# A graph layer on eight cores: half of the adjacency scan loaded first, and every engine's order rewritten

## The diff under test

The two first scan pieces are loaded ahead of weight and own `x`, and the share of them that VectorE sweeps changes from 11, 9, 8, 10 tiles of the four pieces to 4, 10, 14, 10. The one-hot tiles `in_lane` are laid out so that each matmul's 32 columns are contiguous, and they are made and multiplied in two halves of 14 tiles. The rounding of the weight's second half (`clip(1)`) moves from GpSimd to VectorE, `normalise(1)`, `(4)` and `(6)` move from GpSimd to ScalarE and `normalise(3)`, `(7)` and `(10)` are on GpSimd. The call order is new on every engine, as is the number of `keep_awake` matmuls.

```diff
-BY_DVE = (11, 9, 8, 10)
+BY_DVE = (4, 10, 14, 10)
...
-    in_lane = sb("in_lane", [P, PARTS, LANES, SCAN], F16)
+    in_lane = sb("in_lane", [P, PARTS, SCAN, LANES], F16)
...
         def load():
+            load_scan(0)
+            load_scan(1)
             load_weight(0)
             load_weight(1)
             load_x(0)
             load_x(1)
-            load_scan(0)
-            load_scan(1)
             load_scan(2)
             load_scan(3)
-            sp.dma_start(adj_in[:, :, :], own_adj[:, :, :]).then_inc(adj_landed, 16)
+            load_adj()
...
-        def indices(n):
-            pe.wait_ge(lanes_ready, n + 1)
-            for t in range(SCAN):
-                mm = pe.matmul(index_ps[n], in_lane[:, n, :, t], node_in_turn[:, n, :, t], start=(t == 0),
+        def indices(n, part):
+            pe.wait_ge(nodes_ready, n + 1)
+            pe.wait_ge(lanes_ready, 2 * n + part + 1)
+            for t in range(part * (SCAN // 2), (part + 1) * (SCAN // 2)):
+                mm = pe.matmul(index_ps[n], in_lane[:, n, t, :], node_in_turn[:, n, :, t], start=(t == 0),
                                stop=(t == SCAN - 1))
...
-        pe.wait_ge(w_landed[1], 16)
-        keep_awake(pe, 8)
-        w_sum_all()
-        keep_awake(pe, 12)
-        transposes(0)
-        keep_awake(pe, 4)
-        transposes(1)
-        keep_awake(pe, 14)
+        pe.wait_ge(scan_landed[0], 16)
+        keep_awake(pe, 13)
         bases(0)
         keep_awake(pe, 8)
-        indices(0)
-        keep_awake(pe, 4)
+        indices(0, 0)
+        keep_awake(pe, 13)
+        w_sum_all()
+        indices(0, 1)
+        keep_awake(pe, 11)
+        transposes(0)
+        transposes(1)
+        keep_awake(pe, 8)
         transposes(2)
         transposes(3)
+        keep_awake(pe, 4)
         products(0)
+        keep_awake(pe, 3)
+        bases(1)
         products(1)
-        keep_awake(pe, 6)
-        bases(1)
-        keep_awake(pe, 2)
         products(2)
+        keep_awake(pe, 1)
+        indices(1, 0)
+        indices(1, 1)
         products(3)
-        indices(1)
-        keep_awake(pe, 3)
...
-        def lanes_of(n, placed):
+        def lanes_of(n, part, placed):
+            half = SCAN // 2
+            wide, tiles = [P, half, LANES], slice(n * SCAN + part * half, n * SCAN + (part + 1) * half)
             dve.wait_ge(tables_ready, 4)
             dve.wait_ge(dve_step, placed)
-            dve.tensor_tensor(in_lane[:, n], across(place_lane, n, LANES), lane_n[:, :, :], ALU.is_equal)
+            dve.tensor_tensor(in_lane[:, n, part * half:(part + 1) * half, :], lane_n[:, :].unsqueeze(1).to_broadcast(wide),
+                              place_lane[:, tiles].unsqueeze(2).to_broadcast(wide), ALU.is_equal).then_inc(lanes_ready, 1)
...
         invert_scalars()
-        statistics(0)
-        aggregate(0)
-        statistics(1)
-        statistics(2)
-        statistics(3)
-        aggregate(1)
-        aggregate(2)
-        w_variance()
-        aggregate(3)
-        coefficients(0)
+        last_sweep = sweep(1)
         last_sweep = sweep(0)
-        w_coefficients()
-        coefficients(1)
-        last_sweep = sweep(1)
         find(0, last_sweep)
         counted_at = count_found(0)
         place_found(0, counted_at)
         placed = split_places(0)
+        total_found(0)
+        lanes_of(0, 0, placed)
         turned_at0 = turns_of(0, placed)
-        lanes_of(0, placed)
         nodes_of(0, turned_at0)
+        lanes_of(0, 1, placed)
+        statistics(0)
+        statistics(1)
+        aggregate(0)
+        aggregate(1)
+        statistics(2)
+        statistics(3)
+        w_variance()
+        aggregate(2)
+        aggregate(3)
+        coefficients(0)
+        w_coefficients()
+        coefficients(1)
+        index_of(0)
         last_sweep = sweep(2)
-        index_of(0)
+        clip(1)
         last_sweep = sweep(3)
...
         normalise(0)
-        normalise(1)
+        normalise(3)
         normalise(2)
         clip(0)
-        clip(1)
-        normalise(3)
         gather(0)
```

More of the change, by code:

```diff
@@ L196, in fast_program @@
     byte_top = sb("byte_top", [P, 1])
-    lane_n, turn_n = sb("lane_n", [P, LANES, SCAN], I16), sb("turn_n", [P, TURNS * FILLED, SCAN], I16)
+    lane_n, turn_n = sb("lane_n", [P, LANES], I16), sb("turn_n", [P, TURNS * FILLED, SCAN], I16)
     node_i, node = sb("node_i", [P, SCAN], I32), sb("node", [P, SCAN], F16)
@@ L224, in fast_program @@
     w_seen_sem, w_summed, w_var_ready, w_sd_ready = sem("w_seen"), sem("w_summed"), sem("w_var"), sem("w_sd")
-    w_coef_ready, w_scaled, wq_ready = sem("w_coef"), sem("w_scaled"), sem("wq_ready")
+    w_coef_ready, w_scaled, wq_ready = sem("w_coef"), sem("w_scaled"), [sem(f"wq_ready{h}") for h in range(2)]
     rpar_ready, coef_set = sem("rpar_ready"), sem("coef_set")
@@ L233, in fast_program @@
     counts_ready, base_ready, base_read = sem("counts"), sem("base"), sem("base_read")
-    lanes_ready, index_made, index_ready = sem("lanes"), sem("index_made"), sem("index_ready")
+    nodes_ready, lanes_ready, index_made, index_ready = sem("nodes"), sem("lanes"), sem("index_made"), sem("index_ready")
     over_ready, over_summed = sem("over_ready"), sem("over_summed")
@@ L291, in load_weight, with load_adj @@
             sp.dma_start(w_sb[:, chunks, :], weight[:, chunks, :]).then_inc(w_landed[h], 16)
+        def load_adj():
+            sp.dma_start(adj_in[:, :, :], own_adj[:, :, :]).then_inc(adj_landed, 16)
         def store(g):
@@ L331, in products @@
                 if i == 0 and c % 2 == 0:
-                    pe.wait_ge(wq_ready, c // 2 + 1)
+                    pe.wait_ge(wq_ready[c // 2], 1)
                 mm = pe.matmul(psum[:, I_BANK + i % 2, :], xqT[:, p % 2, i % 2 * FT + c, :], wq[:, c, :],
@@ L365, in bases @@
                       stop=True).then_inc(base_ready, 1)
-        def indices(n):
-            pe.wait_ge(lanes_ready, n + 1)
-            for t in range(SCAN):
-                mm = pe.matmul(index_ps[n], in_lane[:, n, :, t], node_in_turn[:, n, :, t], start=(t == 0),
+        def indices(n, part):
[3 more added lines that the diff above has]
+                mm = pe.matmul(index_ps[n], in_lane[:, n, t, :], node_in_turn[:, n, :, t], start=(t == 0),
                                stop=(t == SCAN - 1))
-            mm.then_inc(index_made, 1)
+            if part == 1:
+                mm.then_inc(index_made, 1)
         def spread_scalars():
@@ L403, in tensor_fast @@
+        transposes(0)
+        transposes(1)
+        keep_awake(pe, 8)
         transposes(2)
         transposes(3)
+        keep_awake(pe, 4)
         products(0)
+        keep_awake(pe, 3)
+        bases(1)
         products(1)
-        keep_awake(pe, 6)
-        bases(1)
-        keep_awake(pe, 2)
         products(2)
+        keep_awake(pe, 1)
+        indices(1, 0)
+        indices(1, 1)
         products(3)
-        indices(1)
-        keep_awake(pe, 3)
-        sums(1, 3, hi)
+        sums(0, 0, hi)
@@ L415, in tensor_fast @@
+        sums(1, 0, lo)
+        sums(0, 0, lo)
+        sums(0, 2, lo)
+        sums(0, 1, hi)
+        sums(1, 2, lo)
+        sums(0, 2, hi)
+        sums(1, 1, lo)
+        sums(0, 3, hi)
+        sums(1, 3, lo)
+        sums(1, 3, hi)
+        sums(3, 1, hi)
+        sums(3, 2, hi)
+        sums(1, 1, hi)
+        sums(2, 2, hi)
+        sums(2, 3, hi)
+        sums(0, 1, lo)
+        sums(2, 1, hi)
         sums(1, 0, hi)
+        sums(2, 0, hi)
         sums(0, 3, lo)
-        sums(1, 2, hi)
@@ L418, in tensor_fast @@
[L418 to L434, removed]
         transposes(4)
         transposes(5)
-        sums(3, 1, hi)
-        sums(2, 1, lo)
@@ L439, in tensor_fast @@
-        sums(0, 1, hi)
-        sums(2, 3, lo)
+        sums(3, 0, hi)
+        sums(1, 2, hi)
+        sums(3, 3, hi)
         sums(3, 0, lo)
         sums(3, 1, lo)
-        sums(3, 2, lo)
[L444 to L454, removed]
+        sums(2, 3, lo)
+        products(4)
+        transposes(6)
@@ L455, in tensor_fast @@
+        transposes(7)
+        sums(2, 1, lo)
+        products(5)
+        sums(2, 0, lo)
+        sums(2, 2, lo)
+        sums(3, 2, lo)
         products(6)
@@ L458, in tensor_fast @@
         sums(4, 0, lo)
+        sums(5, 0, lo)
+        sums(5, 1, lo)
         transposes(8)
-        sums(5, 0, hi)
+        sums(5, 1, hi)
         transposes(9)
-        sums(5, 1, hi)
-        sums(4, 1, lo)
+        sums(7, 0, lo)
         sums(6, 0, lo)
         sums(6, 0, hi)
+        sums(5, 0, hi)
+        sums(7, 1, hi)
+        sums(6, 1, lo)
         sums(7, 0, hi)
-        sums(7, 0, lo)
-        sums(7, 1, hi)
         products(8)
         transposes(10)
+        sums(7, 1, lo)
         transposes(11)
         products(9)
-        sums(7, 1, lo)
+        sums(4, 1, lo)
+        sums(4, 1, hi)
         sums(6, 1, hi)
-        sums(6, 1, lo)
         products(10)
         products(11)
+        sums(9, 3, lo)
         flag_sum()
+        sums(9, 2, hi)
```

(80 more changed lines are left out.)

## The computation

```python
def layernorm(x): m = mean(x); v = var(x); return (x - m) / sqrt(v + 1e-5)

h = maximum(layernorm(x), 0)                       # x: 4096 x 512
w = (weight - mean(weight)) / std(weight)          # weight: 512 x 512
wq = round(abs(clip(w / wgt_alpha, -1, 1)) * 7) / 7 * sign(w) * wgt_alpha
xq = round(minimum(h / act_alpha, 1) * 15) / 15 * act_alpha
s = relu(xq @ wq)                                  # "support"
sq = round(minimum(s / act_alpha2, 1) * 15) / 15 * act_alpha2
x = x + adj @ sq                                   # adj: 4096 x 4096, about 1 in 2000 entries is not zero
h = maximum(layernorm(x), 0)
x = x + L1(h)                                      # attention layer; with mask only on the diagonal it returns h
```

## Where the time went without the edit

| what | value |
|---|---|
| time, median of 3 runs | 69.21 us (68.96 to 69.90) |
| the profiled execution's own time | 69.24 us |
| its span, slowest core (all cores) | 67.4 us (63.7 to 67.4) |
| granted TensorE clock, mean by core | 0.903 to 0.955 |

### One profiled run, no edit

The page is one execution under the profiler, slowest core; times in us unless marked ns, Lnnn a source line. Parts: engine busy times, 40 slices in busy tenths (PEclk is TensorE's granted clock), DMA queues, the critical chain, the costliest instruction groups (busy, mean ns, idle before and its releaser), DMA issues.

```text
span 67.4 us, 1053 instructions; the slowest of 8 cores (63.7 to 67.4 us)
## 1 busy us (share of the span) xinstructions
PE 47.0 (70%) x289; PEld 27.3 (40%) x289; DVE 44.9 (67%) x126; ACT 38.7 (57%) x88; POOL 26.9 (40%) x51
## 2 busy tenths in 40 slices
PE   0300919906997199999899999999999999900000
PEld 0200508505774198337395426444546434300000
DVE  2600005999766949503969897699999999699600
ACT  1707980068999920089760275899799957711000
POOL 5988500017559104864004897610906000680000
PEclk9999999999999955559999999999999999996555
DMA  0999899999999710388820473782000000004750
GB/s 0 282 326 185 153 387 396 369 284 328 303 355 354 265 68 5 55 226 295 248 114 0 91 219 157 201 215 61 0 0 0 0 0 0 0 15 169 277 181 10
DMA packets 2523, 11.11 MB, mean 165 GB/s; under 512 B 338, under 2 KB 338, under 8 KB 2130
## 3 DMA queue, kind: packets, MB, share of 16 engines
q1 hardware_dynamic: 1872, 7.87, 36.4%
q0 software_dynamic: 640, 3.15, 16.0%
q10 hardware_dynamic: 2, 0.00, 0.0%
HBM read 9.96 MB, written 1.05 MB: 163 GB/s over the span
## 4 chain that ended last, share of the span: by engine, by line
PE 40%; DVE 31%; DMA 14%; issue 6%; SPq 1%; POOL 1%; ACT 1%; DVEq 0%; POOLq 0%
DMA x_in<-own_x 14%; PE psum L333 13%; DVE x_bn L634 9%; PE psum L352 9%; PE psum L312 8%; PE psum L370 6%; PE psum L322 4%; DVE lo L656 3%; DVE x L769 2%; DVE o_bn L774 2%; DVE in_lane L721 2%; DVE x_lin L645 2%; DVE place L696 1%; DVE x_mv L638 1%; SPq L291 1%
## 5 line engine op out<-in xcount | busy, mean ns | idle before, releaser
L312 PE MATMUL psum<-ones,ident 128*128 128x256 f16 x61 | 12.3, 371 | 3.5 <-DMA w_sb<-weight 3.5
L333 PE MATMUL psum<-wq,xqT 128*128 128x512 f16 x48 | 13.2, 422 | 0.0
L920 POOL DMA_INDIRECT late_in<-nodes,index x8 | 8.1, 1013 | 10.8 <-DVE index L732 9.3
L509 ACT ACTIVATE sr<-psum,sc 128x512 uint16<-128x512 f32 x12 | 8.1, 685 | 6.5 <-PE psum L333 6.4
L352 PE MATMUL psum<-support,lo 128*128 128x512 f16 x32 | 10.4, 380 | 0.1
L312 PEld LDWEIGHTS psum<-ones,ident 128*128 128x128 f16 x61 | 7.7, 135 | 6.4 <-DMA w_sb<-weight 3.6
L352 PE MATMUL psum<-support,hi 128*128 128x512 f16 x32 | 10.2, 379 | 0.0
L634 DVE BATCH_NORM_STATS2 x_bn<-x_in 128x6 f32<-128x512 f32 x4 | 2.6, 682 | 7.4 <-DMA x_in<-own_x 7.4
L333 PEld LDWEIGHTS psum<-wq,xqT 128*128 128x128 f16 x48 | 4.9, 107 | 6.0 <-issue 1.6
L501 ACT ACTIVATE xqT<-psum,byte_top 128x1024 f16<-128x1024 f16 x6 | 6.6, 1108 | 1.2 <-PE psum L322 1.1
L910 POOL TENSOR_SCALAR zq<-late_in,x_lin 128x512 uint8<-128x512 f32 x5 | 5.0, 1003 | 5.6 <-issue 4.9
(11 more groups left out here) (98 smaller groups left out, 75.0 us busy)
## 6 DMA issues: line engine op xcount, KB each, us to landing
scan<-adj_scan SPq DMA_DIRECT2D x2, 1024.0 KB, 14.0
scan<-adj_scan SPq DMA_DIRECT2D x2, 768.0 KB, 16.0
w_sb<-weight SPq DMA_DIRECT2D x2, 512.0 KB, 5.0
x_in<-own_x SPq DMA_DIRECT2D x2, 512.0 KB, 9.7
adj_in<-own_adj SPq DMA_DIRECT2D x1, 1024.0 KB, 19.9
out<-res SPq DMA_DIRECT2D x4, 256.0 KB, 2.8
late_in<-nodes,index POOLq DMA_INDIRECT x8, 5.0
par_row<-scalars ACTq DMA_DIRECT2D x1, 0.0 KB
```

Source lines behind the costliest of these rows:

```text
L312: pe.matmul(keep_ps, ident[:, :], ones[:, :].bitcast(F16), start=True, stop=True)
L333: mm = pe.matmul(psum[:, I_BANK + i % 2, :], xqT[:, p % 2, i % 2 * FT + c, :], wq[:, c, :], start=(c == 0), stop=(c == FT - 1))
L509: act.activation(sr[:, p % 2, i % 2, :], psum[:, I_BANK + i % 2, :], ACT.Relu, scale=sup_coef).then_inc(sr_ready, 1)
L920: pool.indirect_dma_start(late_in[:, k, :], None, nodes[k // FILLED][:, :], bass.IndirectOffsetOnAxis(ap=index[:, k:k + 1], axis=0)).then_ ...
```

## Forecast, written ahead of the run

TensorE was taken to bound the kernel once both index lists stand. Gains of 3.5 us (clock), 0.5 us (index tiles) and 1 us (waits), less 1 us for VectorE, gave 4 us: 65.2 us, range 62.5 to 68.6.

## On the chip

The kernel now needs 4.0% less time.

The changed kernel takes 66.35 us (median of 4 runs, 65.91 to 66.60) against 69.08 us for the kernel before (4 runs). The ratio is 0.960, with an interval of 0.952 to 0.967: 4% faster. In some executions the cores of one die run behind the others (in all five with the old load order); the ratios leave such executions out where others remain, so a ratio can differ a little from the quotient of the two medians, and from the profiled executions of four of the experiments, which were of this kind, it is mainly distances between two events on the same core that are used.

The account below looks back on a forecast made before the run.

Parts of the forecast that it names:

- The bound: TensorE bounds the kernel once both index lists stand, busy 9.60 of 9.8 then 12.14 of 12.2 us; start this block earlier.
- The way to a slower kernel that was named: TensorE idles for late x, clock falls inside products and sums, late rounding holds the block: about 70 us; chance slower 0.07.
- The second list: Second index matmuls, ending at 35.4 us before, would end at 29 to 31 us, 5 us sooner, though data land no earlier.
- 3.5 us from the clock: TensorE at 1.2 GHz from 23.5 to 30.5 us before; full clock there would gain 3.5 us.
- 0.5 us for each group of index matmuls: Contiguous stationary tiles on TensorE would take perhaps 0.5 us from each 1.96 us index group.
- First products at 22 us, first index at 14 us: With scan loaded first, first index ready near 14 instead of 25 us, first products near 22 instead of 27 us.
- 1 us lost on VectorE: Rounding of half the weight moves onto VectorE and costs about 1 us.
- 1 us from waits: Shorter waits would give 1 us of the summed gain; the second index's chain no longer waits behind slow products.
- new short waits in general: New short waits will open, one reason not all 5 us reach the end; no size of their own given.

## Looking back

### Why the prediction was right in size and wrong in its largest term

**The main cause.** The kernel became 4% faster (69.08 to 66.35 us) because its second index list, whose gathered tiles feed the rest, is written 4.5 us sooner (median core: 35.3 to 30.8 us). All of it is won ahead of the sums: with the new order only up to that list, and the old one behind, the kernel was faster still (65.42 us, ratio 0.944 against 0.960). The last sum follows this list: with the old order behind it the distance from list to last sum was 23.7 to 24.0 us in the median in four kernels (the kernel before, the same with more fillers, the same with only TensorE's calls around the list moved, and the changed kernel up to the list), while the list stood anywhere from 35.3 to 31.5 us. Two steps make up the 4.5 us. VectorE's sweeps end 1.4 us sooner. And from there to the list it takes 4.8 instead of 7.7 us, mainly because the numbering matmul no longer stands on TensorE behind two product groups (eight matmuls): VectorE's wait for it fell from 3.3 to 0.4 us on the slowest core. Putting only TensorE's calls in the new order shortened that stretch by 1.6 us and gave a ratio of 0.988 (0.976 to 1.001). The rest, about 2.8 us of the list's 4.5 us, is put down to the loads and VectorE's order by elimination, as the old tile layout moved the list by 0.1 us only and with the fillers left out the stretch stayed at 4.9 us; no run has the loads and VectorE's order alone. Together they let the first list be made before own `x` is there and start the first products 2.2 us sooner; with the loads alone put back, the changed kernel took 75.5 us. How much is the loads' and how much is due to VectorE's order can't be separated by these runs.

**The bound: right.** It was said that TensorE bounds the kernel once both lists stand, so that the change must start this block earlier. The second list stands 4.5 us earlier and the last sum ends 3.4 us earlier. The way to a slower kernel that was named, the clock falling again inside products and sums, did not happen: on the slowest core the granted clock was 1.00 from 26.2 to 57.5 us, and four product matmuls took 1.04 us at 30.8 us and 1.02 us at 40.2 us, which is the 2.4 GHz level.

**The second list: right.** The end of its matmuls was put at 29 to 31 us, 5 us sooner; they ended at 30.9 us on the slowest core, 4.5 us sooner (35.4 us before), and the list was written at 30.8 us in the median. The data landed no earlier, as said (the last scan piece at 24.3 us, 23.3 us before), but they were not the limit either: the last sweep began at 25.3 us, behind VectorE's own calls.

**3.5 us from the clock: wrong, and the largest term.** The prediction read a stretch of 7 us in which TensorE was busy at half clock and took half of it as gain. But the stretch began with index matmuls that take 1.94 us at either level, and not all of it held up what followed. The clock indeed was full at the first four product matmuls on all eight cores (1.03 to 1.04 us). But with all 61 fillers left out of the changed kernel the first products ran at 1.2 GHz (1.89 instead of 1.03 us for four matmuls) and the time was 65.88 us (ratio 0.954, 0.939 to 0.969), no slower. What counts is only what stands behind the slow matmuls. In the old order the numbering stood behind eight of them, and there a full clock was worth 2.3 us on the way to the list (5.4 us against 7.7 us on cores that held it when fillers were added). In the new order it stands behind four, which are done before it is due. Order and clock remove the same wait; the prediction gave 3.5 us to the clock and only 1 us to waits.

**0.5 us for each group of index matmuls: mis-sized, and not on the path.** A group fell from 1.94 to 1.20 us, 0.7 us each. With the old layout put back in the changed kernel the second list moved by 0.1 us, as VectorE was busy elsewhere when the matmuls ended, and the ratio was 0.968 (0.955 to 0.981), not to be told from 0.960.

**First products at 22 us, first index at 14 us: too early.** The prediction took the bytes moved as if each load came whole before the next. Transfers of several loads were under way at once, and each came whole later than that: all four scan pieces in the kernel before at 23.3 us (said: 20.5), own `x` in the changed kernel at 18.1 us (said: 15) and own adjacency at 26.8 us (said: 24), each on the slowest core. The first product started at 24.7 us in the median (26.8 before) and the first gather was issued at 24.4 us (26.2 before). The first list's matmuls were half done at 16.4 us on the slowest core, but the second half stood behind 13 fillers and the weight's sum, until 20.4 us. The list was written at 22.0 us, behind the statistics on VectorE, and the gathers stood on GpSimd behind three normalisations, which need the later `x`, and a rounding. So the early first list was worth only 1.8 us to the gathers.

**1 us lost on VectorE: the size held** (the moved rounding takes 0.83 us), and it stands where it can cost: the last sweep began only when it was over, 1.0 us after its data. VectorE's sweeps still end 1.4 us sooner. What the rounding elsewhere would give back was not tried.

**1 us from waits: too small ahead of the list, and the sign was wrong behind it.** Ahead of the list VectorE's wait for the numbering alone fell by 2.9 us. Behind it, the prediction expected new short waits in general but put no loss in its sum. The stretch became 1.3 us longer: the gathered tiles came only 1.8 us sooner against a list that came 4.5 us sooner, and TensorE ran dry between 37.5 and 39.6 us on the slowest core. With the old order put back behind the list, the stretch was again 23.7 us and the kernel 1.7% faster by the two ratios, whose intervals touch. Moving only the one VectorE call that the profile names, which makes `lo` (the lower half of `adj`) for an own pair, did not help (ratio 0.965, 0.953 to 0.978): TensorE then waited for transposed tiles. Which of the other calls behind the list costs the time is not known.

The predicted 65.2 us was 1.2 us low: 4 us were forecast and 2.7 us came. The 1.3 us that were lost behind the list are of that size. That the sum came so near is in part luck: its clock term stood in for the wait of the numbering and for sweeps that end sooner.

### What to carry to other kernels

A stretch at half clock is worth only what waits behind it. Look for the call that is held up, and ask whether moving it ahead of the slow work gives the same; here that moved the list by 1.6 us in the median, where added fillers moved it by 2.3 us, but only on the four cores on which they held the clock.

When loads are reordered, the in-order queues must be reordered with them: one mismatch cost about 9 us here. And an order rewritten on both sides of a milestone should be timed for each side alone: the front was worth 5.6%, and with the new back 4.0% were left.

A wait that the profile names at the end of a chain is not yet a gain: taking it away showed the next one at once.

### What the runs showed of the hardware

The granted clock in the profile's rows is not the whole truth about TensorE's speed early in a program. In the changed kernel without fillers its column read 1.00 all through 15 to 35 us on the slowest core, while the first four product matmuls took 1.89 us, which is the 1.2 GHz level. Likewise the changed kernel's 13 fillers at 16.31 us took 2.96 us, 0.23 us each, at a granted clock of 1.00, and on core 3 the same 13 took 2.96 us at a granted clock of 0.50. The column seems to know a level only from the first change that it records; a matmul's own duration tells the level. The Trainium skill, "TensorE: Matmul & The Clock Gate", under "Seeing it yourself", warns that the recorded clock events have been unreliable on trn2; the trace agrees.

The index matmuls with strided tiles took 1.94 us for 28 at either level (mean granted clock 0.58 from 23.3 to 25.3 us and 1.00 from 33.4 to 35.4 us in the kernel before), so the array's clock did not set their pace. Their loads of the stationary tile were busy for 1.85 us of it, which points to the loads.

The same program with the same queue of loads had its first scan piece in between 5.9 and 8.3 us, depending on the core. In each of the pairs of cores 0 and 1, 2 and 3, 4 and 5, 6 and 7 one core had it 1.1 to 2.2 us before the other, in the changed kernel and in the four experiments that load the scan first; which of the two changed from execution to execution. The mean granted clock said little on which core was slow: cores at 0.88 and 0.89 had spans of 63.8 and 63.0 us, cores at 0.98 had 62.4 to 63.1 us.
